# First phase of a graph network: two in-order lanes replaced by three streams per graph in four x buffers, merged by a table of planned times

**Trace summary.** The page is one execution under the profiler, slowest core; times in us unless marked ns, Lnnn a source line. Parts: engine busy times, 40 slices in busy tenths (PEclk is TensorE's granted clock), DMA queues, the critical chain, the costliest instruction groups (busy, mean ns, idle before and its releaser), DMA issues. The chain is left out here.

```text
span 3887.8 us, 48640 instructions
## 1 busy us (share of the span) xinstructions
PE 2833.5 (73%) x15862; PEld 1955.2 (50%) x15862; DVE 2018.9 (52%) x6141; ACT 1302.3 (33%) x3394; POOL 1219.0 (31%) x1242
## 2 busy tenths in 40 slices
PE   2678888887888888888888888846998455549900
PEld 1456555555555565555555655534775233337600
DVE  3355555555555555555555555333444555544455
ACT  1244343343443343433434433312443111125500
POOL 3122332332322323323223223112000687730077
PEclk9689888898898898888988988968999666669955
DMA  4000000010000000100000000002112444233243
GB/s 131 1 22 18 19 31 17 17 33 6 28 30 10 27 17 17 33 17 17 33 6 28 28 11 17 3 8 62 54 55 62 134 123 122 62 111 84 64 126 91
DMA packets 201218, 172.49 MB, mean 44 GB/s; under 512 B 24225, under 2 KB 166252, under 8 KB 200332
## 3 DMA queue, kind: packets, MB, share of 16 engines
q1 hardware_dynamic: 143437, 115.73, 9.7%
q0 software_dynamic: 17216, 35.29, 3.0%
q10 hardware_dynamic: 40320, 18.37, 1.7%
HBM read 115.70 MB, written 53.61 MB: 44 GB/s over the span
## 5 line engine op out<-in xcount | busy, mean ns | idle before, releaser
L1572 POOL DMA_INDIRECT work<-moe_out,row_of x256 | 257.5, 1006 | 669.4 <-issue 427.0
L487 POOL TENSOR_TENSOR rstd<-var,minus_half 128x4 f32<-128x4 f32 x96 | 110.3, 1149 | 576.2 <-DVE var L465 576.2
L1937 PE MATMUL PS<-experts,work 128*128 x832 | 275.0, 439 | 0.4 <-ACT work L2060 0.2
L1396 ACT ACTIVATE work<-PS,sm 128x128 f32<-128x128 f32 (+3 forms) x256 | 131.4, 525 | 274.2 <-DVE sm L1451 274.2
L1342 PE MATMUL PS<-work 128*128 128x128 f32 x1280 | 187.0, 305 | 41.3 <-POOL work L1505 41.0
L1342 PEld LDWEIGHTS PS<-work 128*128 128x128 f32 x1280 | 178.1, 219 | 70.6 <-POOL work L1505 67.3
L1955 PE MATMUL PS<-experts,work 128*128 (+1 forms) x1392 | 210.9, 282 | 0.1
L1505 POOL TENSOR_TENSOR work<-ident,sm 128x256 f32<-128x256 f32 x128 | 78.4, 612 | 397.2 <-DVE sm L1457 394.5
L1955 PEld LDWEIGHTS PS<-experts,work 128*128 128x128 f32 (+1 forms) x1392 | 177.2, 191 | 3.9 <-issue 0.9
L2016 DVE SCALAR_TENSOR_TENSOR work<-work,PS 128x341 f32<-128x341 f32 x136 | 69.6, 512 | 170.8 <-ACT work L2008 170.8
L1930 PE MATMUL PS<-ident,work 128*128 128x128 f32 x280 | 78.8, 282 | 106.5 <-DMA work<-moe_in 104.6
(11 more groups left out here) (448 smaller groups left out, 7369.5 us busy)
## 6 DMA issues: line engine op xcount, KB each, us to landing
adjT<-in_adj_t_dram SPq DMA_DIRECT2D x24, 1024.0 KB, 5.3
work<-moe_in SPq DMA_DIRECT2D x280, 64.0 KB, 1.8
moe_out<-work ACTq DMA_DIRECT2D x280, 64.0 KB, 1.5
adjT<-in_adj_dram SPq DMA_DIRECT2D x16, 1024.0 KB, 5.2
experts<-in_adj_t_dram SPq DMA_DIRECT2D x8, 1024.0 KB, 5.3
carry_x<-x SPq DMA_DIRECT2D x24, 256.0 KB, 2.3
x<-in_x_dram SPq DMA_DIRECT2D x16, 256.0 KB, 2.8
work<-moe_out,row_of POOLq DMA_INDIRECT x256, 2.7
```

Source lines behind the costliest of these rows:

```text
L487: nc.gpsimd.tensor_tensor(rstd[u][:], var[u][:], minus_half[:], ALU.pow).then_inc(S[f"rstd{u}"], 1)
L1396: ins = nc.scalar.activation(work[u][:, 7 + h, 0:w], PS[u][:, h, 0:w], ACT.Exp, scale=HDA ** -0.5, bias=sm[u][:, 1 + t, h:h + 1], accum_ou ...
L1572: nc.gpsimd.indirect_dma_start(out=b.got[k][:, cols(t)], out_offset=None, in_=moe_out[0:P * TILES(n)], in_offset=bass.IndirectOffsetOnAxis ...
L1937: mm = nc.tensor.matmul(PS[j % 2][:, 1 + b, 0:hidden], work[j % 2][:, 3, cols((j // 2) % 2)], w(expert[j]), start=True, stop=True)
```

**Timings so far.**

| | us |
|---|---|
| median of three runs | 3889.8 (3889.19 to 3894.99) |
| the profiled execution, own time | 3889.67 |
| its span | 3887.8 |
| TensorE busy | 2833.5 (73% of the span) |
| VectorE busy | 2018.9 (52%) |
| ScalarE busy | 1302.3 (33%) |
| GpSimd busy | 1219.0 (31%) |

**Reference program.**

```python
x = x + L0_gnn(layernorm(x), adj)      # graph attention, softmax over 512 neighbours
x = x + L0_ffn(layernorm(x))           # mamba2 block, chunks of 128
x = x + L1_gnn(layernorm(x), adj)      # adj @ (x @ W) + b
x = x + L1_ffn(layernorm(x))           # top-1 of 32 experts
x = x + L2_gnn(layernorm(x), adj)      # convolutions, affinities, GRU

def L2_ffn(x):                         # x is layernorm(x) of the sum above
    h = rmsnorm(x, ln1_w)
    ...
    x = x + y @ wo.T
    flat = rmsnorm(x, ln2_w).reshape(-1, C)
    probs = softmax(flat @ router_w.T)          # 8 experts, the best 2
    tp, ti = top_k(probs, 2)
    ...
x = x + L2_ffn(layernorm(x))
x = x + L3_gnn(layernorm(x), adj)
x = x + L3_ffn(layernorm(x))           # top-2 of 16 experts, a norm at the end
```

**Patch.** Each graph's work in the first phase is divided into three streams that each have a place of their own in every engine's order: the first norm (`pre`), the main chain from the graph attention to the attention's sum, and the router's tail. x and xh have four buffers instead of two; the two new pairs lie in the SBUF space of the experts' weights, whose load for the 8 experts therefore moves from setup into the table phase behind the first phase. The tail gets tiles of its own (`work` slots 13 and 14, `sm` row 7, PSUM bank 2), and the main chain of the lane's next graph waits at two places for it (`a_x`, `route_placed`). A new table gives the order on each engine. Elsewhere `x[u]` and `xh[u]` become `x4[g % 4]` and `xh4[g % 4]`, which is not shown.

```diff
+        x4 = [x[0][:], x[1][:], tok(experts[:, 0:N]), tok(experts[:, N:2 * N])]
+        xh4 = [xh[0][:], xh[1][:], tok(experts[:, 2 * N:3 * N]), tok(experts[:, 3 * N:4 * N])]
...
-            load(e2_w1[:], d["e2_w1_t"]); load(e2_w3[:], d["e2_w3_t"])
-            for f in range(FCH):
-                load(e2_w2[0:FW[f], :, f, :], d["e2_w2_t"][P * f:P * f + FW[f]])
...
-            turn(pe, "gat", g, xh[u])
+            turn(pe, "gat", g, xh4[g % 4])
             yield
             pe.wait_ge(S[f"chan{u}"], of_lane(g, TURNS, "gat"))
             nc.tensor.matmul(PS[u][:, 3, :], gat_wdst[:], xT[u][:], start=True, stop=True)
             for t in range(T):
-                mm = nc.tensor.matmul(PS[u][:, 2, t:t + 1], xT[u][:, cols(t)], gat_wa[:, 0:1], start=True, stop=True)
+                mm = nc.tensor.matmul(PS[u][:, 0, t:t + 1], xT[u][:, cols(t)], gat_wa[:, 0:1], start=True, stop=True)
             mm.then_inc(S["gat_halves"], 1)
             yield
+            if g >= U:
+                pe.wait_ge(S["a_x"], at(g - U))
             for t in range(T):
                 mm = nc.tensor.matmul(PS[u][:, 1, cols(t)], xT[u][:, cols(t)], gat_w[:], start=True, stop=True)
             mm.then_inc(S["gat_products"], 1)
...
                 if it == 1:
                     pe.wait_ge(S["gat_src"], at(g))
+                    if g >= U:
+                        pe.wait_ge(S["route_placed"], at(g - U))
...
-            dve.wait_ge(S[f"x_in{u}"], 16 * (g // U + 1))
-            stats_vector(dve, ch, "gat", g)
-            yield
             dve.wait_ge(S[f"adj_in{u}"], 16 * (g // U + 1))
             nc.vector.tensor_scalar(adjT[u][:], adjT[u][:], 0.0, NEG, ALU.is_le, ALU.mult).then_inc(S["gat_penalty"], 1)
             yield
-            apply_vector(dve, "gat", g)
-            yield
             dve.wait_ge(S["gat_halves"], at(g))
-            nc.vector.tensor_copy(sm[u][:, 0, 0:T], PS[u][:, 2, 0:T]).then_inc(S["gat_src"], 1)
+            nc.vector.tensor_copy(sm[u][:, 0, 0:T], PS[u][:, 0, 0:T]).then_inc(S["gat_src"], 1)
...
+        def pre_vector(dve, ch, g):
+            u = g % U
+            yield
+            dve.wait_ge(S[f"x_in{g % 4}"], 16 * (g // 4 + 1))
+            if g >= U:
+                dve.wait_ge(S[f"normed{u}"], of_lane(g - U, NORMS, "attn"))
+            stats_vector(dve, ch, "gat", g)
+            yield
+            if g >= 4:
+                dve.wait_ge(S["e2_base"], at(g - 4))
+            apply_vector(dve, "gat", g)
+
+        def pre_gpsimd(pool, g):
+            yield
+            rstd_of(pool, "gat", g)
...
-            pe.wait_ge(S["a_normed"], at(g, 1, 2))
-            turn(pe, "e2", g, sent[u])
-            yield
-            pe.wait_ge(S[f"chan{u}"], of_lane(g, TURNS, "e2"))
-            for t in range(T):
-                mm = nc.tensor.matmul(PS[u][:, 1, E2 * t:E2 * (t + 1)], work[u][:, 1, cols(t)], e2_router[:],
+
+        def tail_tensor(pe, g):
+            u = g % U
+            yield
+            pe.wait_ge(S["t_normed"], at(g))
+            for t in range(T):
+                mm = nc.tensor.transpose(PS[u][:, 2, cols(t)], sent[u][:, t, :], ident[:])
+            mm.then_inc(S["e2_turned"], 1)
+            yield
+            pe.wait_ge(S["e2_chan"], at(g))
+            for t in range(T):
+                mm = nc.tensor.matmul(PS[u][:, 2, E2 * t:E2 * (t + 1)], work[u][:, 13, cols(t)], e2_router[:],
                                       start=True, stop=True)
             mm.then_inc(S["e2_logits"], 1)
             yield
             route_ranks(pe, E2, u, at(g))
...
+        def tail_scalar(act, g):
+            u = g % U
             yield
             act.wait_ge(S["a_x"], at(g))
-            squares(act, u)
-            yield
-            turned_out(act, "e2", g, work[u][:, 1, :], a_ln2[:])
+            for t in range(T):
+                ins = nc.scalar.activation(work[u][:, 14, cols(t)], xh4[g % 4][:, t, :], ACT.Square,
+                                           accum_out=sm[u][:, 7, t:t + 1])
+            ins.then_inc(S["t_squares"], 1)
+            yield
+            act.wait_ge(S["e2_turned"], at(g))
+            nc.scalar.activation(work[u][:, 13, :], PS[u][:, 2, :], ACT.Copy, scale=a_ln2[:]).then_inc(S["e2_chan"], 1)
             yield
             route_exp(act, u, at(g))
...
+        def tail_vector(dve, ch, g):
+            u = g % U
+            yield
+            dve.wait_ge(S["t_squares"], at(g))
+            nc.vector.tensor_scalar(sm[u][:, 7, 4:8], sm[u][:, 7, 0:T], 1.0 / P, RMS_EPS, ALU.mult, ALU.add)\
+                .then_inc(S["t_mean_sq"], 1)
+            yield
+            dve.wait_ge(S["t_rms"], at(g))
             if g >= U:
                 dve.wait_ge(S[f"scattered{u}"], 16 * 2 * T * (g // U))
-            rms_apply(dve, u, at(g, 1, 2), sent[u][:])
+            nc.vector.tensor_tensor(sent[u][:], xh4[g % 4], sm[u][:, 7, 8:12].unsqueeze(2).to_broadcast([P, T, P]),
+                                    ALU.mult).then_inc(S["t_normed"], 1)
             yield
             dve.wait_ge(S["e2_logits"], at(g))
-            ch.link(nc.vector.tensor_copy(lg[u][:, :, 0:E2], PS[u][:, 1, 0:T * E2].rearrange("p (t e) -> p t e", t=T)))
+            ch.link(nc.vector.tensor_copy(lg[u][:, :, 0:E2], PS[u][:, 2, 0:T * E2].rearrange("p (t e) -> p t e", t=T)))
             route_choose(dve, ch, E2, u)
...
+        def tail_gpsimd(pool, g):
+            u = g % U
+            yield
+            pool.wait_ge(S["t_mean_sq"], at(g))
+            nc.gpsimd.tensor_tensor(sm[u][:, 7, 8:12], sm[u][:, 7, 4:8], minus_half[:], ALU.pow).then_inc(S["t_rms"], 1)
             yield
             pool.wait_ge(S["a_x"], at(g))
-            nc.gpsimd.tensor_tensor(x[u][:], x[u][:], xh[u][:], ALU.add).then_inc(S["e2_base"], 1)
-            yield
-            mean_square_rms(pool, u, at(g, 1, 2))
+            nc.gpsimd.tensor_tensor(x4[g % 4], x4[g % 4], xh4[g % 4], ALU.add).then_inc(S["e2_base"], 1)
...
+                if n == E2:
+                    @block.sync
+                    def _(sp):
+                        sp.dma_start(e2_w1, d["e2_w1_t"]).then_inc(S["weights_in"], 16)
+                        sp.dma_start(e2_w3, d["e2_w3_t"]).then_inc(S["weights_in"], 16)
+                        for f in range(FCH):
+                            sp.dma_start(e2_w2[0:FW[f], :, f, :], d["e2_w2_t"][P * f:P * f + FW[f]]).then_inc(S["weights_in"], 16)
+                        sp.wait_ge(S["weights_in"], 16 * (2 + FCH))
...
+        def streams(name, engine, ch, g):
             if name == "tensor":
-                return (gat_tensor(engine, g), mamba_tensor(engine, g), gcn_tensor(engine, g), top1_tensor(engine, g))
+                return ((), (gat_tensor(engine, g), mamba_tensor(engine, g), gcn_tensor(engine, g), top1_tensor(engine, g),
+                             gru_tensor(engine, g), attn_tensor(engine, g)), (tail_tensor(engine, g),))
             if name == "scalar":
-                return (gat_scalar(engine, g), mamba_scalar(engine, g), gcn_scalar(engine, g), top1_scalar(engine, g))
+                return ((), (gat_scalar(engine, g), mamba_scalar(engine, g), gcn_scalar(engine, g), top1_scalar(engine, g),
+                             gru_scalar(engine, g), attn_scalar(engine, g)), (tail_scalar(engine, g),))
             if name == "vector":
-                return (gat_vector(engine, ch, g), mamba_vector(engine, ch, g), gcn_vector(engine, ch, g), top1_vector(engine, ch, g))
-            return (gat_gpsimd(engine, g), mamba_gpsimd(engine, ch, g), gcn_gpsimd(engine, g), top1_gpsimd(engine, g))
-
-        def back_steps(name, engine, ch, g):
-            if name == "tensor":
-                return gru_tensor(engine, g), attn_tensor(engine, g)
...
         START = {
-            "vector": [0, 20, 32, 78, 88, 95, 103, 110, 117, 124, 145, 152, 159, 174, 181, 242, 254, 286, 350, 372, 414,
...
-                       3088, 3115, 3126],
...
...
+            "vector": [[1205, 1391],
+                       [1640, 1640, 1900, 1966, 1966, 1973, 1997, 1997, 2022, 2034, 2051, 2060, 2104, 2163, 2163, 2163,
...
+                        4851, 4908, 4950, 5109],
+                       [5216, 5381, 5496, 5496, 5496]],
+            "gpsimd": [[0],
+                       [193, 292, 292, 310, 531, 718, 718, 718, 718, 731, 854, 931, 988, 1026, 1088, 1592, 1895, 1925,
+                        2294, 2405, 2625, 2625, 2753, 2753, 2826, 2826, 2958, 2962, 2985, 3278, 3451, 3544],
+                       [3748, 4720]],
         }
-        APART = 1570
-        def lane(name, engine, ch, first):
-            for g in range(first, B, U):
-                for steps in (*front_steps(name, engine, ch, g), *back_steps(name, engine, ch, g)):
-                    yield from steps
-        def two_graphs(engine, ch, name):
-            lanes = [lane(name, engine, ch, u) for u in range(U)]
-            for steps in lanes:
-                next(steps)
```

(86 more changed lines are left out.)

60 lines of the change are left out of this document (17 added, 43 removed), and 29 rows, old and new, of the table START.

**After the run.** Faster: a run takes 4.4% less time than it did.

| | before | after |
|---|---|---|
| median, us | 3892.4 (3889.2 to 3895.3) | 3722.2 (3716.1 to 3729.2) |
| ratio, 95% interval | | 0.9563 (0.9539 to 0.9588) |
| span of the profiled execution | 3887.8 | 3727.5 |
| granted TensorE clock, mean | 0.834 | 0.849 |

What follows compares the result with a forecast made beforehand. The prediction took a lane's chain, lengthened by waits in shared in-order queues, to bound the first phase. From 3890 us it took 75 us for 15 intervals and 10 us at the opening: 3805 us, between 3740 and 3880.

Steps and rivals of the forecast that it cites:

- What bounds the phase: First phase: a lane's own chain of 303 us, lengthened by waits in shared in-order queues; TensorE busy 0.83, not full.
- What leaves the chain: Attention's sum to next graph's first transposes, 19.4 us: nearly all can leave, 19 us per lane cycle, 9.5 us per graph.
- The discount: First phase: fuller queues give part of 9.5 us per graph back; 5 us counted for each of 15 intervals, 75 us.
- TensorE's work per graph: First phase: TensorE's work stays, 126 us per graph at this clock, so its share would rise to 0.88.
- the reasoning from busy shares: First phase: clock was lower where TensorE was emptier, 0.76 against 0.87, so denser work should not cost clock.
- The start: Opening of the kernel: 4.2 MB of expert weights leave it, 13 us less, of which 10 us were taken.
- the 13 us worked out from the DMA's active share: Opening's DMA: 194 GB/s at a share of 0.60, 323 GB/s while active, so 4.2 MB less saves 13 us.
- The way to the slower side: First phase: interval grows like planned units, 1570 to 1751, to 169 us, giving 4140 us; chance of slower 0.12.

**Why the prediction had the direction right and the size wrong.**

The time was forecast as 3805 us, between 3740 and 3880, by a sum of 75 us for 15 intervals between graphs and 10 us at the start. It is 3722 us, 170 us under the kernel before, outside the range.

The main cause. The first phase has two lanes of graphs that share in-order engines. The change lets the next graph of a lane begin before the attention's sum of the graph ahead of it, instead of 19.4 us behind it, and orders the steps of the two lanes anew for that. Neither of the two does it alone. With both undone, and only the new buffers kept, a graph costs 150.7 us; with the new order but the next graph's opening, norm and router tail one behind the other again 151.2 us; with the opening but the old order 149.0 us; with both 143.0 us. The two single gains, -0.5 and 1.7 us, don't make 7.7. The times of these four kernels are 3878, 3848, 3844 and 3722 us. This holds for these two orders; an order made for lanes that stay closed was not tried.

How they work together is seen in the parts of a lane's cycle. The new order makes the GRU and attention blocks 22 us shorter (131.0 to 109.0 us), and all kernels that use it have that; all of them also take some 4 us more from the probabilities to the gcn's addition. With the next graph's opening late and the tail ahead of it (closed), the new order pays for its gain elsewhere too: 40 instead of 30 us from the attention's sum to the next graph's probabilities, and 44 instead of 37 us for the top-1 experts, which the other lane runs beside that. With the early opening these two are 31 and 36 us. So the time that the opening saves is not seen at the opening but in the top-1 block beside it and in the steps up to the probabilities. What in the new order makes the GRU and the attention shorter was not taken apart.

A part of what the closed order loses is TensorE's clock. In the 30 us behind the attention's sum the granted clock is 0.71 in the mean with the new order closed, 0.81 with only the opening late, 0.86 in the changed kernel, and 0.94 with the old order closed; TensorE is busy for 0.84 of these 30 us in the first two and 0.93 in the third. At 0.86, the 25.2 busy us of the closed order would be 20.8, so an estimate from these rows is 4 of the 8.2 us per graph. From 75 us behind the sum to the next one, where the other lane runs its attention, it is the other way round: 0.81 in the kernel before and with the old order closed, 0.89 to 0.90 in all kernels with the new order. So the clock may have a part in the 22 us as well. No run changes the clock and nothing else, so both shares stay open.

One wait of TensorE shows the exchange: its idle time before the transposes of probabilities, and who ended it (us, times; weight loads and matmuls both counted). First the kernel before, then the changed one:

```profile
  ACT work L558: 212.8, 65
```

```profile
  ACT work L562: 10.6, 2
```

It is gone with the new order closed as well, 11.3 us, and stays with the old order in the new buffers, 215.0 us. So the wait disappears and no time per graph is won: closed, the new order is longer in the top-1 block and ahead of the probabilities instead.

Now the steps of the forecast.

- What bounds the phase was said to be a lane's chain with its waits in shared queues, TensorE not full. That TensorE isn't full held: it is busy 0.86 of the long stretch after (1286 of 1500 us), 0.83 before. The chain itself held only in part, as the next step shows.
- What leaves the chain: the 19 us from the sum to the next graph's transposes, "nearly all of it". This is the first of two steps that failed. The transposes did move by 20.8 us (from 19.4 us behind the sum to 1.4 us ahead of it), but the way from the sum to the next graph's probabilities did not get shorter, 30.8 us after 29.7: what the early steps win is waited away ahead of the probabilities. Giving 11 us of the opening back (first transposes 10.0 us behind the sum) cost 7 us over the whole kernel, which the measurement hardly resolves, giving back all of it 69 us, and the router's tail with it 126 us. A piece of the chain isn't worth its length. That a lane's cycle became 18.8 us shorter, nearly the 19 us of this step, is a coincidence: GRU and attention gave 22.7 us of it and the way from the sum to the probabilities none.
- The discount is the second step that failed, and the one that put the number off: of 9.5 us per graph I kept 5, since fuller queues give part back, and measured were 8.4 (151.4 to 143.0), 126 instead of 75 us. The reasoning was as wrong as the size. It took the order of all other steps for a neutral thing that can only lose, while under the old order the opening gives 1.7 us and under the new one 8.2. Had the old order been kept, 5 us would have been too much.
- TensorE's work per graph was taken as fixed at 126 us. Between the first and the last sum it went from 1871.8 / 15 = 124.8 to 1819.1 / 15 = 121.3 us, as the granted clock of the long stretch rose from 0.88 to 0.92. That denser work need not cost clock was right here, though not by the reasoning from busy shares: a row of the kernel before has 1.00 for the first 60 us, in which TensorE is busy for 3. The Trainium skill ("TensorE: Matmul & The Clock Gate", section "What's actually happening") says that activity releases the throttle. The traces agree in part. Over the long stretch they show 0.81 at a busy share of 0.75, 0.88 at 0.83 and 0.92 at 0.86, but also 0.88 at 0.85 with the old order and only the opening early, and 0.93 at 0.84 with 11 us of the opening given back. How much of the 126 us is owed to the clock no run here separates. The last of these kernels has TensorE busy for 118.6 us per graph, 2.7 less than the changed kernel, and takes 143.3 us per graph all the same, so less TensorE time doesn't shorten the interval by itself.
- The start: 10 us forecast for 4.2 MB of loads, measured 14.1 (51.6 to 37.5 us); the 13 us worked out from the DMA's active share were the better number.
- The first graph was not in the sum. It runs partly alone, and from its norm to its sum it took 255.4 instead of 277.0 us, 21.6 us that neither the interval nor the start holds. This piece comes with the new order alone: with the new order closed the first sum comes at 286.2 us, with the old order in the new buffers at 316.2.
- The way to the slower side was that the new table's longer plan (1751 units per graph against 1570) shows in the time. It did not: the interval fell by 5.6%. Planned times say only which step stands ahead of which. But that an order can do such a thing is true: the old order with each graph 7.5 us nearer to the one before took 4326 us, 448 us more than closed, the worst miss of my expectations.

**What to carry to other kernels.**

Where several streams are merged into in-order queues, the gain of a shorter chain and the gain of a new merge order must be estimated and tested together, in a two-by-two (neither, each alone, both): here they gave 33 and 30 us one by one and 156 us together. A wait that disappears from the trace is no gain until the interval between two equal instructions of successive rounds falls, so read that interval first (one line of the trace has it), then cut a round into parts to see where the wait went. Count the first round by itself, because the pace of the others doesn't hold it.

**What the runs showed of the hardware that was not expected.**

- The same instructions with the same waits took from 3721 to 4326 us by their order in the queues alone; in the long stretch of the slowest, TensorE's busy share fell to 0.75 and its granted clock to 0.81. The Trainium skill ("PSUM — Partial Sum Buffer", section "Engine vs sequencer instructions") says that the queues of ScalarE, VectorE and GpSimd are strictly first in, first out. The traces agree: in the kernel before and in the one with its order and the new buffers, some 3500 instructions of VectorE between the first and the last sum follow each other in the same sequence of operations and shapes but for one pair. And with the opening's steps put 14 to 21 us later in the queues, and the step that they lead to in its old place, a graph cost 3.9 us more.
- The matmuls of the top-1 block's expert products ran at half the rate for some microseconds in a stretch that looked dense: 2.08 us for two instructions that take 1.13 us otherwise. Rows of the changed kernel (start, duration):

```profile
1313.07 2.08 PE L1022 MATMUL PS<-xT,e_w 128*128 128x512 f32 x2
...
1317.53 1.13 PE L1022 MATMUL PS<-xT,e_w 128*128 128x512 f32 x2
```

  It is the clock: TensorE was granted the upper of its two levels (2.4 GHz) ahead of these rows, the lower (1.2 GHz) in them, and the upper again behind them, and in the slow stretch it was busy without a gap.

```profile
1300.00:1306.00 6.00, 4.40 (x21) 2.39 (x21) 4.36 (x22) 3.41 (x6) 1.01 (x1) 1.00 0.00 0
...
1309.00:1312.00 3.00, 3.00 (x5) 0.60 (x3) 2.90 (x15) 0.69 (x1) 3.00 (x3) 0.50 0.00 0
...
1317.50:1322.00 4.50, 4.16 (x27) 1.95 (x27) 0.26 (x2) 2.70 (x5) 0.00 (x0) 1.00 0.00 0
```

  In the 6 us of the first row TensorE had waited three times, 0.4 to 0.7 us each. So the changed kernel, whose granted clock is higher in the mean, has this group slower, which groups of instructions by line and shape show for 600 to 2300 us, first of before, then of after (busy us, mean ns, idle before):

```profile
L1009 PE MATMUL PS<-xT,e_w 128*128 128x512 f32 x132 | 72.0, 628 | 1.2
```

```profile
L1022 PE MATMUL PS<-xT,e_w 128*128 128x512 f32 x138 | 108.9, 882 | 0.0
```
